# A node stage moved into the edge rounds of a two-layer graph kernel

### What does this kernel compute?

```python
h = relu(layernorm(x))
mean_edge = segment_sum(edge_attr, dst) / max(counts, 1)
x = x + softplus(concat([h, mean_edge, global0]) @ W.T) - log(2)   # first layer
h = relu(layernorm(x))                                             # the h table
q, k, v = h @ Wq.T, h @ Wk.T, h @ Wv.T
alpha = segment_softmax((q[dst] * k[src]).sum(1) / sqrt(128), dst)
out = x + relu(segment_sum(v[src] * alpha, dst) @ Wp.T + bp + h)   # second layer
```

### What was edited?

The node stage goes into rounds 7 to 30, one pair a round for 24 pairs, and the 25th pair follows the last group. The work on a pair lies in three successive rounds. Nodes are on partitions, so the inverse count is a scalar of each partition and the update need not be turned; counts are brought to that side by a matmul with ones. The Ln of the softplus has a scale and a bias of 0.5, which takes in the log(2). GpSimd takes a pair's sums and counts out, clears them behind it, and joins x; ScalarE issues the stores to the table. GpSimd also adds the pairs a second time, so that VectorE reduces four columns in place of seven, and VectorE does this sum ahead of adding an earlier group's window. GpSimd clears `top` before the first round. Cut to its core:

```diff
-NODE_START = 6
+NODE_START = 7
 # GpSimd
             def add_pairs(slot, n, used):
...
                 pool.tensor_tensor(hot_pairs[:, slot, 0:HALF, 0:W], onehot32[:, slot, 1:1 + HALF, 0:W],
-                                   onehot32[:, slot, 1 + HALF:J, 0:W], ALU.add).then_inc(pairs_added, 1)
+                                   onehot32[:, slot, 1 + HALF:J, 0:W], ALU.add).then_inc(pairs_halved, 1)
+                pool.wait_ge(pairs_halved, n + 1)
+                pool.sem_inc(hot_turn, 1)
+                pool.tensor_tensor(hot_pairs[:, slot, QUARTER:HALF, 0:W], hot_pairs[:, slot, QUARTER:HALF, 0:W],
+                                   hot_pairs[:, slot, 0:QUARTER, 0:W], ALU.add).then_inc(pairs_added, 1)
+            def join_x(n, p):
+                pool.wait_ge(softp_ready, n + 1)
+                pool.tensor_tensor(softp, softp, X[:, bass.ds(p * PAIR, PAIR), :], ALU.add).then_inc(x_joined, 1)
+            def clear_sums(n, p):
+                pool.wait_ge(sums_taken, 2 * n + 2)
+                pool.tensor_copy(sums_norms[:, :, bass.ds(p * PN, PN)],
+                                 zero[:, :].unsqueeze(2).to_broadcast([P, 2, PN])).then_inc(pair_cleared, 1)
+            def take_sums(n, p, added):
+                pool.wait_ge(sums_added, added)
+                pool.tensor_copy(pair_sums, acc[:, bass.ds(p * PN, PN)]).then_inc(sums_taken, 1)
+                pool.tensor_copy(pair_counts, norm[:, bass.ds(p * PN, PN)]).then_inc(sums_taken, 1)
+            def node_round(k, p=None, follow=True):
+                for i in range(RING):
+                    if i == 1 and p is not None and follow:
+                        join_x(p - 1, p - 1)
+                    if i == 2 and p is not None:
+                        take_sums(p, p, (p + NODE_START) * RING)
+                    add_pairs(i, k * RING + i, k * RING + (i - RING + 1))
+                    if i == 3 and p is not None:
+                        clear_sums(p, p)
...
 # TensorE
+            def project(n):
+                pe.wait_ge(h1T_ready, n + 1)
+                pe.wait_ge(sums_taken, 2 * n + 2)
+                for t in range(PAIR):
+                    pe.matmul(count_ps[:, t:t + 1], pair_counts[:, t * NT:(t + 1) * NT], ones[:, 0:1], ...)
+                for t in range(PAIR):
+                    pe.matmul(edge_ps[:, t, :], pair_sums[:, t * NT:(t + 1) * NT], WeT[:, :], ...)
+                for t in range(PAIR):
+                    mm = pe.matmul(node_ps[:, t, :], h1T[:, t * NT:(t + 1) * NT], WnT[:, :], ...)
...
                 for i in range(RING):
                     sums(i % 2, i, (k + 1) * 16, g, 2)
                     turn_sums((i - 1) % 2, (i - 1) % RING, g - 1, 2)
-                    if pair is not None and i == 0:
-                        turn_h1(pair)
-                if pair is not None:
-                    project_nodes(pair)
+                    if i == 0 and lag >= 2:
+                        turn_h2(p - 2)
+                    if i == 1 and lag >= 2:
+                        query(p - 2)
+                    if i == 1 and p is not None:
+                        turn_h1(p)
+                    if i == 2 and p is not None:
+                        project(p)
 # ScalarE
+            def node_round(k, p, lag=2, follow=True):
                 copy_sums1(0, k * RING, 2)
+                if lag >= 1:
+                    softplus(p - 1)               # Abs, Exp, Ln
+                if lag >= 2:
+                    copy_h2T(p - 2)
                 copy_sums1(1, k * RING + 1, 2)
+                copy_h1T(p)
                 copy_sums1(0, k * RING + 2, 2)
+                if lag >= 2:
+                    store_query(p - 2, p - 2)
+                if lag >= 1:
+                    root_h2(p - 1)
                 copy_sums1(1, k * RING + 3, 2)
+                if lag >= 1:
+                    make_h2(p - 1, p - 1)         # and its store to the table
+                make_h1(p + 1, p + 1)
 # VectorE
                     make_onehot(i, group_cols(dst_w, g), g - RING + 1)
+                    if not first or i >= 1:
+                        sum_onehot((i - 1) % RING, g - 1, g - RING + 1)
                     if not first or i >= 2:
                         add_sums(i % 2, load_base(dve, g - 2), g - 2)
-                    if not first or i >= 1:
-                        sum_onehot((i - 1) % RING, g - 1, g - RING + 1)
+                    if i == 1 and lag >= 1:
+                        add_update(p - 1, p - 1)
+                        statistics(p - 1, p - 1)
+                    if i == 3 and lag >= 1:
+                        scale_h2(p - 1)
+                    if i == 3 and p is not None:
+                        make_update(p)
...
+            def make_update(n):
+                dve.wait_ge(projected, n + 1)
+                dve.tensor_scalar(inverse[:, :], count_ps, 1.0 / P, 1.0, ALU.mult, ALU.max)
+                dve.reciprocal(inverse[:, :], inverse[:, :])
+                for t in range(PAIR):
+                    j = dve.scalar_tensor_tensor(out=update[:, t, :], in0=edge_ps[:, t, :], scalar=inverse[:, t:t + 1],
+                                                 in1=global_rep, op0=ALU.mult, op1=ALU.add)
+                dve.tensor_tensor(update, update, node_ps, ALU.add).then_inc(update_ready, 1)
+            def add_update(n, p):
+                dve.wait_ge(x_joined, n + 1)
+                dve.scalar_tensor_tensor(out=X[:, bass.ds(p * PAIR, PAIR), :], in0=update, scalar=0.0, in1=softp,
+                                         op0=ALU.max, op1=ALU.add).then_inc(x1_ready, 1)
```

More of the change, by code:

```diff
@@ L72, in build @@
     PAIRS = TILES // PAIR
-    assert TILES % PAIR == 0 and NODE_START + PAIRS == G // RING and STATS_DONE < NODE_START
-    FIRST = 512
+    assert TILES % PAIR == 0 and NODE_START + PAIRS == G // RING + 1 and STATS_DONE < NODE_START - 1
     NPAD = N + W
@@ L118, in build @@
         g0 = sb("g0", [GF, 1])
-        global_part = sb("global_part", [P, 1])
+        half = sb("half", [NT, 1])
+        zero = sb("zero", [P, 2])
         bp_rep = sb("bp_rep", [NT, P])
@@ L179, in build, with pair_tiles @@
             ("sum", "negmean", "squares", "var", "rstd", "newton", "shift"))
-        stats2 = sb("ln2_stats", [NT, CT, 6])
+        stats2 = sb("ln2_stats", [NT, PAIR, 6])
         mean2, diff2, var2, rstd2, newton2, shift2 = (
[L182 to L203, removed]
-        spare = onehot[:, :, :, :].rearrange("p s j n -> p (s j n)")
-        h1 = spare[0:NT, 0:PAIR * D].rearrange("p (t d) -> p t d", d=D)
-        h1T = spare[:, PAIR * D:PAIR * D + PAIR * NT]
+            sb(f"ln2_{what}", [NT, PAIR]) for what in ("mean", "diff", "var", "rstd", "newton", "shift"))
+        spare = onehot[:, :, :, :].rearrange("p s j n -> p (s j n)")
+        def pair_tiles(region, first):
+            return region[0:NT, first:first + PAIR * D].rearrange("p (t d) -> p t d", d=D)
+        h1 = pair_tiles(spare, 0)
+        h1T = spare[:, PAIR * D:PAIR * D + PN]
+        h2 = pair_tiles(spare, 2 * PAIR * D)
+        update = pair_tiles(spare, 3 * PAIR * D)
+        softp = pair_tiles(spare, 4 * PAIR * D)
         unused = spare[0:NT, 3 * PAIR * D:(3 * PAIR + CT) * D].rearrange("p (t d) -> p t d", d=D)
@@ L279, in build @@
         ln_step = sem("ln_step")
+        ln_turn = sem("ln_turn")
         newton_step = sem("newton_step")
@@ L302, in build @@
         softp_ready = sem("softp_ready")
-        softp_summed = sem("softp_summed")
-        softp_turned = sem("softp_turned")
+        join_turn = sem("join_turn")
+        node_turn = sem("node_turn")
+        x_joined = sem("x_joined")
+        pair_cleared = sem("pair_cleared")
+        sums_taken = sem("sums_taken")
+        half_made = sem("half_made")
+        top_cleared = sem("top_cleared")
         x1_ready = sem("x1_ready")
@@ L307, in build @@
         h2_turn = sem("h2_turn")
+        h1_turn = sem("h1_turn")
         h2_ready = sem("h2_ready")
@@ L424, in _ @@
                 load_edges(last_edges, 0, WIDE + (G - 1) * NW)
-            with sp.Fori(0, CHUNKS) as c:
-                sp.wait_ge(h2_ready, c + 1)
-                sp.dma_start(h_table_t[:, bass.ds(c * CT, CT), :], h2).then_inc(h2_stored, 16)
+                sp.wait_ge(h2_stored, 16 * PAIRS)
+                sp.dma_start(X[:, :, :], x_t).then_inc(x_loaded, 16)
+                sp.wait_ge(h2_stored, 2 * 16 * PAIRS)
             def load_sources(source, slot, engine_done):
@@ L516, in _ @@
             pool.memset(ident[:, :], 0.0).then_inc(const_made, 1)
+            pool.memset(half[:, :], 0.5).then_inc(half_made, 1)
+            pool.memset(zero[:, :], 0.0).then_inc(zeroed, 1)
             pool.memset(ones[:, :], 1.0).then_inc(const_made, 1)
@@ L546, in _ @@
             for g in range(RING):
                 add_pairs(g, g, 0)
-            with pool.Fori(1, G // RING) as k:
-                for i in range(RING):
-                    add_pairs(i, k * RING + i, k * RING + (i - RING + 1))
+            with pool.Fori(1, NODE_START) as k:
```

(249 more changed lines are left out.)

238 lines of the change are left out of this document (56 added, 182 removed).

### Where does the old version spend its time?

How to read it: one execution, slowest core, us unless ns; L and a number is a source line. 1 busy time by engine, 2 the same in 40 slices (tenths; PEclk the granted TensorE clock), 3 DMA queues, 4 the chain that set the end, 5 groups by cost and what they waited for, 6 DMA issues and landing times.

```text
span 2531.1 us, 49283 instructions
## 1 busy us (share of the span) xinstructions
PE 2165.9 (86%) x12275; PEld 2027.9 (80%) x12276; DVE 1377.1 (54%) x2493; ACT 633.9 (25%) x1460; POOL 1677.9 (66%) x1760
## 2 busy tenths in 40 slices
PE   1688885548989899999999999999999999999998
PEld 1576663338888888999888888888888888889898
DVE  2588886825544444555555555555555555555554
ACT  0622224512222222222222222222222222222221
POOL 2233335467777777777777777777777777777772
PEclk8799996655555555555555555555555555555555
DMA  7599991122222222222222222222222222222221
GB/s 135 206 355 332 341 336 49 33 52 56 55 55 55 54 54 55 58 60 60 58 59 58 58 59 59 57 59 58 58 59 59 58 59 59 58 59 59 58 59 28
DMA packets 140662, 227.69 MB, mean 90 GB/s; under 512 B 69569, under 2 KB 99364, under 8 KB 140532
## 3 DMA queue, kind: packets, MB, share of 16 engines
q0 software_dynamic: 50592, 103.71, 16.1%
q1 hardware_dynamic: 83929, 122.17, 15.2%
q10 hardware_dynamic: 6011, 0.53, 0.2%
HBM read 219.86 MB, written 6.42 MB: 89 GB/s over the span
## 4 chain that ended last, share of the span: by engine, by line
POOL 36%; PE 29%; issue 18%; DMA 8%; DVE 3%; ACT 3%; SPq 2%; DVEq 1%; ACTq 0%; POOLq 0%
POOL rows L596 36%; PE pD L823 9%; PE pA L774 6%; PE pB L651 6%; PE pB L797 5%; DMA rows<-h_table,srcs 5%; DMA X<-in_x_dram 2%; DVE work L1242 1%; ACT onehot L929 1%; DMA h_table<-rows 1%; DVEq L384 1%; ACT onehot L960 1%; SPq L456 1%; ACT onehot L918 1%; SPq L397 1%
## 5 line engine op out<-in xcount | busy, mean ns | idle before, releaser
L596 POOL DMA_INDIRECT rows<-h_table,srcs x1581 | 1492.8, 944 | 510.0 <-issue 504.5
L823 PEld LDWEIGHTS pD<-work,rows 128*128 128x128 f32 x3162 | 733.7, 333 | 4.9 <-DVE work L1477 1.3
L823 PE MATMUL pD<-work,rows 128*128 128x56 f32 x3162 | 718.2, 402 | 1.1 <-DVE work L1477 1.1
L1091 ACT ACTIVATE work<-pA 128x512 f32<-128x512 f32 x496 | 257.1, 518 | 1535.0 <-PE pA L774 1533.7
L774 PE MATMUL pA<-ident,rows 128*128 128x128 f32 x1581 | 455.1, 430 | 185.2 <-DMA rows<-h_table,srcs 181.7
L774 PEld LDWEIGHTS pA<-ident,rows 128*128 128x128 f32 x1581 | 314.0, 242 | 214.9 <-issue 168.0
L797 PE MATMUL pB<-QK,work 128*128 x1612 | 358.8, 418 | 0.7 <-ACT work L1091 0.7
L797 PE MATMUL pC<-QK,work 128*128 x1612 | 356.8, 420 | 0.7 <-ACT work L1091 0.7
L797 PEld LDWEIGHTS pB<-QK,work 128*128 128x128 f32 x1612 | 354.1, 333 | 1.1 <-issue 1.1
L797 PEld LDWEIGHTS pC<-QK,work 128*128 128x128 f32 x1612 | 351.3, 333 | 1.1 <-issue 1.1
L543 POOL TENSOR_TENSOR work<-work 128x336 f32<-128x336 f32 x124 | 111.2, 897 | 258.3 <-DVE work L1242 258.3
(11 more groups left out here) (159 smaller groups left out, 1636.8 us busy)
## 6 DMA issues: line engine op xcount, KB each, us to landing
rows<-in_edge_attr_dram SPq DMA_DIRECT2D x124, 832.0 KB, 6.5
work<-h_table SPq DMA_DIRECT2D x3008, 0.5 KB
rows<-h_table,srcs POOLq DMA_INDIRECT x1581
work<-h_table ACTq DMA_DIRECT2D x960, 0.5 KB
X<-in_x_dram SPq DMA_DIRECT2D x1, 3125.0 KB
h_table<-rows SPq DMA_DIRECT2D x10, 312.5 KB
work<-h_table SPq DMA_DIRECT2D x25, 125.0 KB
out_dram<-work SPq DMA_DIRECT2D x25, 125.0 KB
```

The lines of the kernel that those rows point to most:

```text
L596: pool.indirect_dma_start(out=rows[:, slot, j, :], out_offset=None, in_=h_table, in_offset=bass.IndirectOffsetOnAxis(ap=srcs[:, slot, j:j ...
L823: mm = pe.matmul(agg_ps, row_tile(rows_slot, half, j), probs[:, j, :], start=(j == 0), stop=(j == J - 1))
L1091: act.activation(rowsT[:, a:b, :], pA[:, 0, 0:(b - a) * P].rearrange("p (j e) -> p j e", e=P), ACT.Copy).then_inc(rowsT_ready, 1)
```

### How fast was the old version?

| | before |
|---|---|
| median of 3 runs | 2533.27 us (2530.72 to 2534.38) |
| profiled execution, its own time | 2533.26 us |
| its span | 2531.1 us |
| TensorE busy | 2165.9 us (86%) |
| VectorE busy | 1377.1 us (54%) |
| ScalarE busy | 633.9 us (25%) |
| GpSimd busy | 1677.9 us (66%) |
| granted TensorE clock, 200 to 300 us / 500 us to the end | 1.00 / 0.50 of full speed |
| DMA share, 200 to 300 us / 500 us to the end | 0.93 / 0.23 |

### What did the forecast say?

GpSimd's second-stage gathers were taken to set the end, VectorE to carry the added round work: 96 us saved before the first gather less 60 us over 24 rounds gains 36 us, giving 2497 us, 8 in 10 between 2464 and 2524.

### Faster or slower?

New time over old: 1.0217, so slower.

The time after is 2588.78 us, median of four runs (2584.34 to 2590.77), against 2533.67 us before (2530.72 to 2534.38). The ratio is 1.0217, with an interval of 1.0200 to 1.0235: slower by 55 us. The profiled execution took 2584.34 us, its span is 2582.5 us.

A forecast was written before the change was run, and what follows sets the result against it.

The forecast's parts named there:

- the first gather sets the end: Second stage: GpSimd's gathers run almost back to back to the end, so whatever moves the first (516.8 us) moves the end.
- the 126 us between the last addition of one-hot columns and the first gather: Stretch between edge and second stages: nearly all removed, leaving a serial tail of two pairs estimated at 30 us.
- 96 were forecast: Saving behind the last group: the 126 us stretch less the 30 us tail, 96 us to be had.
- VectorE would be busy for some 11.5 us of a round: Edge rounds with node work: 7.5 us of old work after the shorter reduction plus about 4 us new on VectorE.
- waits add 1 us, for a round of 12.5 us: Node rounds: program-order waits (softplus, join, projection) and small operations standing while GpSimd works add 1 us to 11.5 us.
- The way to a slower end that the prediction named: Node rounds: about half of nine small VectorE operations wait 0.8 us each beside GpSimd; 2569 us; slower overall given 0.09.
- its rounds of 15.5 us: Round length if those small VectorE operations wait beside GpSimd; 132 us given back over the rounds.
- where the prediction had 2.5: Growth of each round carrying node work: 2.5 us, 60 us over 24 rounds.
- The prediction booked the shorter reduction as a gain of 1.4 us a round: VectorE's reduction cut from 392 to 224 elements: 0.36 us less a group, the old work of a round 7.5 instead of 8.9 us.

### Why was the prediction wrong?

The main cause of the outcome: the rounds that carry the node stage grew from 10.1 to 16.9 us, 148 us over 22 rounds, which is more than the 93 us that went with the old node stage. Of these 6.7 us a round, 2.6 hang on the place of the softplus in ScalarE's program: moved from the next round to the end of its own, with the same work, the kernel took 2524.6 us instead of 2588.8 us, and rounds 14.3 us.

**That the first gather sets the end: right.** It moved by 51 us, and the stretch behind it stayed at 2014 us.

**That the 126 us between the last addition of one-hot columns and the first gather shrink to a tail of about 30 us: right.** The tail measured 32.5 us, so 93 us were saved, where 96 were forecast.

**That VectorE would be busy for some 11.5 us of a round: nearly right.** It was busy for 12.2 us.

**That waits add 1 us, for a round of 12.5 us: the step that failed.** The waits came to 4.7 us in rounds of 16.9 us, and the kernel to 92 us above the forecast of 2497 us, of which 64 us hang on the place of the softplus. The prediction named the places of the waits (the softplus, the join, the projection), but took them as small losses that add to a busy engine. In fact a ring through four engines, closed by the order of their programs, set the round. The softplus of a pair was ready to be made when VectorE had finished the update, but ScalarE took it up only behind a window copy that waits for TensorE's last sums, a layernorm output, a store and another layernorm output; GpSimd's join, VectorE's add and statistics and the next one-hot followed it, and TensorE waited for that one-hot. That the ring and not VectorE's load set the round is shown by leaving out the same work with and without it. Four small operations of VectorE, left out while the ring was closed, changed the mean round by nothing (16.87 us both times) and the time by 4 us; left out with the softplus moved, they shortened it by 1.45 us and the time by 33 us, to 2491.8 us.

**What the prediction did not name: the clock.** TensorE stood idle for 3.5 us a round, its granted clock fell to 0.79 to 0.90 of full speed in all but one of the 22 rounds, and the sums of the last group of a round took 2.8 to 3.2 us instead of 1.7 us, inside the ring. With idle matmuls added to hold the clock, it was 1.00 in most rounds, these took 15.8 us, and the kernel 2569.2 us: 20 of the 55 us lost. The Trainium skill, page "TensorE: Matmul & The Clock Gate", section "What's actually happening", says that "the default state is throttled, and activity releases the throttle"; the trace agrees as far as it goes: the same 26 matmuls took 1.74 us at the 2.4 GHz level and up to 3.25 us behind the idle stretch, near the 1.2 GHz level, and with idle matmuls in that stretch the clock stayed at 1.00 in 15 of 22 rounds.

**The way to a slower end that the prediction named: the time was close (2569 us), the mechanism was not it.** Small operations of VectorE were to wait 0.8 us each beside GpSimd's additions. Most of them took 150 to 170 ns; three took 240 to 385 ns, and adding the update took 0.94 us where 0.4 had been counted. Together that is about 1 us a round, in place of the 3 us that its rounds of 15.5 us had for it (half of nine times 0.8 us would be 3.6 us). Some 0.7 us of it lay in the ring (adding the update, and one operation of the statistics), but it is not what closed it.

**What is left without the ring.** With the softplus moved, the kernel was still 28 us above the forecast and rounds took 14.3 us, 4.1 us more than before, where the prediction had 2.5. VectorE's sequence sets them, but with waits in it: GpSimd's second addition, meant to relieve VectorE, lengthened them. Undone with the softplus moved, VectorE's busy time rose by 0.4 us and the round fell from 14.3 to 13.6 us (2512.2 us), of which VectorE waited for 1.3 us, nearly what the prediction allowed. The prediction booked the shorter reduction as a gain of 1.4 us a round and the chained addition as free.

### What carries over to other kernels?

When a stage is spread over the rounds of another one, a sum of busy times per engine is only a lower bound: follow one item from engine to engine in the order in which each engine's program takes it up, and count what stands ahead of it at every stop. If the path comes back to the engine it left once a round, the round can't be shorter than the path, as here, where one round shown was 17.5 us long by both. What cured it here was to move the step whose input was ready into the idle time of its engine. Work handed to an idle engine can cost more in the wait for its result than it saves: here 0.6 us a round.

### What did the runs show of the hardware?

- An addition of VectorE with two inputs in SBUF (125x256) took 0.94 us where it started inside an addition of GpSimd that ended 0.66 us later, and 0.43 us where it started as GpSimd's addition ended. In between, with the softplus moved, it took 0.78 and 0.52 us where that addition ended 0.50 and 0.24 us after its start: in all three it ended 0.28 us after GpSimd's. The Trainium skill, page "VectorE: DVE Perf Modes", section "Two Vector instructions with no wait between them", says that the second of two SBUF inputs is read through an interface shared with GpSimd; these durations fit that, but no run here isolates it.
- A lower clock of TensorE costs time only where the engine's work is on the path: with the softplus moved, rounds at 0.88 took 14.23 to 14.66 us and rounds at 1.00 took 14.24 to 14.27 us (from the fourth node round on), while with the ring closed the lower clock cost 1.1 us a round, and with the softplus moved and one addition on GpSimd it again cost as much (14.4 to 14.5 against 13.3 to 13.4 us).
- Rounds without any node work took 8.5 to 8.9 us in both kernels, at a DMA share of 0.96 to 0.99 and 348 to 389 GB/s. The old node rounds of 10.1 us, at 0.90 to 0.96 and 308 to 363 GB/s, showed nearly the same share, although the same edge loads had fitted into shorter rounds.
